# One reciprocal for three chunks in two layer norms, with rounding and scaling interleaved chunk by chunk, and a value product in two halves

### What is the reference?

```
def ln(x, s, b):
    m = mean(x, -1); v = mean((x - m) ** 2, -1)
    return (x - m) * rsqrt(v + 1e-6) * s + b

h = ln(ctx, n1_s, n1_b)                      # norm and projection
q, k, v = h @ wq.T + bq, h @ wk.T + bk, h @ wv.T + bv
x = ctx + softmax(q @ k.T / sqrt(8) + rel_bias) @ v @ w_out.T + b_out
h = ln(x, n2_s, n2_b)                        # context phase
memory = x + relu(h @ ff1.T + b1) @ ff2.T + b2
# target: self attention, then cross attention of 100 tokens on memory, feed-forward
y = y + softmax(qc @ kc.T / sqrt(8) + bias) @ vc @ wc.T + bc
# last: top 10 of 100 tokens by score, attention on ctx, written back
```

### What was edited?

In the two norms of the context, the variance matmul writes its three chunks to three groups of 32 partitions of one PSUM bank (only 32 columns of the mean matrix), so one root and one reciprocal of 96x484 serve all three chunks. A matmul with a 32x128 matrix with a single row of ones ("pick") then spreads each chunk's reciprocals over 128 partitions in PSUM, and the product reads them there. In norm and projection, VectorE does the first chunk's projection ahead of the reciprocal, the other two behind it, and then the three products; ScalarE takes the roundings of one chunk of batch b and the scale and shift of the same chunk of b+1 in turn. In the context phase, spreading uses two banks of the feed-forward and the mean's bank. In the cross attention the value product is issued in two halves: the second half of the step before stands between the two score halves, the first half of the same step behind them; the copy of a batch's result comes one step earlier. Everything else stays.

```diff
+def make_pick(dve, nc, pick, signal, first):
+
+    nc.vector.memset(pick[:, :], 0.0).then_inc(signal, 1)
+    dve.wait_ge(signal, first + 1)
+    for c in range(NC):
+        nc.vector.memset(pick[SUB * c:SUB * c + 1, :], 1.0).then_inc(signal, 1)
+
...
         sq = sb("sq", [128, NC, CH], fp32)
-        sd = sb("sd", [128, NC, CH], fp32)
+        sd = sb("sd", [SUB * NC, CH], fp32)
+        pick = sb("pick", [SUB * NC, 128], fp32)
...
+        r_ps = ctx.enter_context(nc.psum_tensor("r_ps", [128, NC, 512], fp32))
+        spread, picked = (nc.alloc_semaphore(f"p1_{n}") for n in ("spread", "picked"))
...
                     n, w = b * NC + c, CW[c]
                     pe.wait_ge(squared, done(n))
-                    pe.wait_ge(dev, bank_free(n))
-                    nc.tensor.matmul(var_ps[:, 0:w], m.mean_w[:, :], sq[:, c, 0:w], start=True, stop=True).then_inc(var, 1)
+                    if c == 0:
+                        pe.wait_ge(dev, b + 1)
+                    nc.tensor.matmul(var_ps[SUB * c:SUB * c + SUB, 0:CH], m.mean_w[:, 0:SUB], sq[:, c, 0:CH], start=True, stop=True).then_inc(var, 1)
+
+            def spread_deviation(b):
+                pe.wait_ge(recip, b + 2)
+                for c in range(NC):
+                    n, w = b * NC + c, CW[c]
+                    pe.wait_ge(scaled, slot_free(n))
+                    nc.tensor.matmul(r_ps[:, c, 0:w], pick[SUB * c:SUB * c + SUB, :], sd[SUB * c:SUB * c + SUB, 0:w], start=True, stop=True).then_inc(spread, 1)
 
             def project(b):
                 for c in range(NC):
...
+            pe.wait_ge(picked, 2 + NC)
             norm(0)
+            spread_deviation(0)
             pe.wait_ge(s_weights, 16)
             with hinted_loop(nc, pe, 0, B - 1) as b:
                 norm(b + 1)
                 project(b)
+                spread_deviation(b + 1)
             project(B - 1)
 
         @block.gpsimd
...
         def _(act):
-            for s in (dev, normed, q1, q2, k1, k2):
+            act.sem_inc(dev, 1)
+            for s in (normed, q1, q2, k1, k2):
                 act.sem_inc(s, NC)
 
             def deviate(b):
-                for c in range(NC):
-                    n, w = b * NC + c, CW[c]
-                    act.wait_ge(var, done(n))
-                    act.wait_ge(scaled, slot_free(n))
-                    nc.scalar.activation(sd[:, c, 0:w], var_ps[:, 0:w], ACT.Sqrt, bias=m.eps[:, 0:1]).then_inc(dev, 1)
-
-            def norm(b):
-                for c in range(NC):
-                    n, w = b * NC + c, CW[c]
-                    act.wait_ge(scaled, done(n))
-                    act.wait_ge(v_mm, slot_free(n))
-                    nc.scalar.activation(xn[:, c, 0:w], xc[:, c, 0:w], ACT.Identity, scale=m.column("e_n1s"), bias=m.column("e_n1b")).then_inc(normed, 1)
-
-            def split(b):
-                for c in range(NC):
-                    n, w = b * NC + c, CW[c]
-                    act.wait_ge(q_out, done(n))
-                    act.wait_ge(q_st[c], 48 * b + 48)
-                    nc.scalar.activation(qp[0][:, c, 0:w], q[:, c, 0:w], ACT.Copy).then_inc(q1, 1)
-                    act.wait_ge(k_out, done(n))
-                    act.wait_ge(k_st[c], 48 * b + 48)
-                    nc.scalar.activation(kp[0][:, c, 0:w], k[:, c, 0:w], ACT.Copy).then_inc(k1, 1)
-                    act.wait_ge(q_rest, done(n))
-                    nc.scalar.activation(qp[1][:, c, 0:w], q[:, c, 0:w], ACT.Copy).then_inc(q2, 1)
-                    act.wait_ge(k_rest, done(n))
-                    nc.scalar.activation(kp[1][:, c, 0:w], k[:, c, 0:w], ACT.Copy).then_inc(k2, 1)
+                n = b * NC + NC - 1
+                act.wait_ge(var, done(n))
+                act.wait_ge(spread, slot_free(n))
+                nc.scalar.activation(sd[:, :], var_ps[0:SUB * NC, 0:CH], ACT.Sqrt, bias=m.eps[0:SUB * NC, 0:1]).then_inc(dev, 1)
+
+            def norm(b, c):
+                n, w = b * NC + c, CW[c]
+                act.wait_ge(scaled, done(n))
+                act.wait_ge(v_mm, slot_free(n))
+                nc.scalar.activation(xn[:, c, 0:w], xc[:, c, 0:w], ACT.Identity, scale=m.column("e_n1s"), bias=m.column("e_n1b")).then_inc(normed, 1)
+
+            def split(b, c):
+                n, w = b * NC + c, CW[c]
+                act.wait_ge(q_out, done(n))
+                act.wait_ge(q_st[c], 48 * b + 48)
+                nc.scalar.activation(qp[0][:, c, 0:w], q[:, c, 0:w], ACT.Copy).then_inc(q1, 1)
+                act.wait_ge(k_out, done(n))
+                act.wait_ge(k_st[c], 48 * b + 48)
+                nc.scalar.activation(kp[0][:, c, 0:w], k[:, c, 0:w], ACT.Copy).then_inc(k1, 1)
+                act.wait_ge(q_rest, done(n))
+                nc.scalar.activation(qp[1][:, c, 0:w], q[:, c, 0:w], ACT.Copy).then_inc(q2, 1)
+                act.wait_ge(k_rest, done(n))
+                nc.scalar.activation(kp[1][:, c, 0:w], k[:, c, 0:w], ACT.Copy).then_inc(k2, 1)
 
             act.wait_ge(s_first, 16 * (3 + len(ROWV)))
             deviate(0)
-            norm(0)
+            for c in range(NC):
+                norm(0, c)
             with hinted_loop(nc, act, 0, B - 1) as b:
                 deviate(b + 1)
-                split(b)
-                norm(b + 1)
-            split(B - 1)
+                for c in range(NC):
+                    split(b, c)
+                    norm(b + 1, c)
+            for c in range(NC):
+                split(B - 1, c)
 
...
-            for s in (centred, recip, scaled, q_out, k_out, v_out):
+            dve.sem_inc(recip, 1)
+            for s in (centred, scaled, q_out, k_out, v_out):
                 dve.sem_inc(s, NC)
+            nc.vector.memset(sq[:, NC - 1, CW[NC - 1]:CH], 0.0).then_inc(picked, 1)
+            make_pick(dve, nc, pick, picked, 1)
             nc.vector.memset(v[:, :, :, :], 0.0).then_inc(v_zero, 1)
...
-                for c in range(NC):
-                    n, w = b * NC + c, CW[c]
-                    dve.wait_ge(dev, done(n))
-                    nc.vector.reciprocal(sd[:, c, 0:w], sd[:, c, 0:w]).then_inc(recip, 1)
-                    dve.wait_ge(recip, done(n))
-                    nc.vector.tensor_tensor(xc[:, c, 0:w], xc[:, c, 0:w], sd[:, c, 0:w], ALU.mult).then_inc(scaled, 1)
-
-            def project(b):
-                for c in range(NC):
+
+            def invert(b):
+                dve.wait_ge(dev, b + 2)
+                nc.vector.reciprocal(sd[:, :], sd[:, :]).then_inc(recip, 1)
+
+            def scale(b):
+                for c in range(NC):
+                    n, w = b * NC + c, CW[c]
+                    dve.wait_ge(spread, done(n))
+                    nc.vector.tensor_tensor(xc[:, c, 0:w], xc[:, c, 0:w], r_ps[:, c, 0:w], ALU.mult).then_inc(scaled, 1)
+
+            def project(b, chunks=range(NC)):
+                for c in chunks:
                     n, w = b * NC + c, CW[c]
...
             norm(0)
+            invert(0)
+            scale(0)
             edges()
             for b in range(B - 1):
                 norm(b + 1)
-                project(b)
+                project(b, (0,))
+                invert(b + 1)
+                project(b, (1, 2))
+                scale(b + 1)
...
+            pe.wait_ge(picked, 2 + NC)
+            wide = (f1_ps[:, 0, :], f1_ps[:, 1, :], mean_ps[:, :])
...
+                    if c == 0:
+                        pe.wait_ge(scaled, slot_free(n + NC - 1))
                     nc.tensor.matmul(mean_ps[:, 0:w], m.mean_w[:, :], x1[:, c, 0:w], start=True, stop=True).then_inc(mean, 1)
...
                     pe.wait_ge(squared, done(n))
-                    pe.wait_ge(dev, bank_free(n))
-                    nc.tensor.matmul(var_ps[:, 0:w], m.mean_w[:, :], sq[:, c, 0:w], start=True, stop=True).then_inc(var, 1)
+                    if c == 0:
+                        pe.wait_ge(dev, b + 1)
+                    nc.tensor.matmul(var_ps[SUB * c:SUB * c + SUB, 0:CH], m.mean_w[:, 0:SUB], sq[:, c, 0:CH], start=True, stop=True).then_inc(var, 1)
                 last_keys_values([1, 2])
+                pe.wait_ge(recip, b + 2)
+                pe.wait_ge(relu, b * (4 * NC) + 2)
+                pe.wait_ge(centred, done(b * NC + NC - 1))
+                for c in range(NC):
+                    nc.tensor.matmul(wide[c][:, 0:CW[c]], pick[SUB * c:SUB * c + SUB, :], sd[SUB * c:SUB * c + SUB, 0:CW[c]], start=True, stop=True).then_inc(spread, 1)
+                pe.wait_ge(scaled, done(b * NC + 1))
                 for c in range(NC):
...
-                for c in range(NC):
-                    n, w = b * NC + c, CW[c]
-                    act.wait_ge(var, done(n))
-                    act.wait_ge(scaled, slot_free(n))
-                    nc.scalar.activation(sd[:, c, 0:w], var_ps[:, 0:w], ACT.Sqrt, bias=m.eps[:, 0:1]).then_inc(dev, 1)
+                act.wait_ge(var, done(b * NC + NC - 1))
+                act.wait_ge(spread, slot_free(b * NC + NC - 1))
```

(64 more changed lines are left out.)

### What did one profiled run look like?

One profiled execution on the slowest core, in us unless ns is written; L12 is line 12 of the kernel. 1 busy time (PEld: TensorE's weight loads), 2 busy tenths in 40 slices (PEclk: granted clock), 3 DMA queues, 4 the chain that ended last, 5 costly groups with the idle time before them and its releaser, 6 DMA issues. The chain is left out here.

```text
span 4850.3 us, 186902 instructions
## 1 busy us (share of the span) xinstructions
PE 4345.4 (90%) x70786; PEld 2368.8 (49%) x70786; DVE 3651.7 (75%) x7506; ACT 3047.6 (63%) x5487; POOL 1359.4 (28%) x2290
## 2 busy tenths in 40 slices
PE   4549999999999999999999999999967785799968
PEld 2224555555555555555555555555523334544436
DVE  6749998998988998899899899889833334566522
ACT  2226887887887878888788788778743441134422
POOL 5562332323323323233232332323112213200000
PEclk6669999999999999999999999999989997689988
DMA  3541111111111111112111111111123323101012
GB/s 106 143 115 42 41 47 47 41 50 41 47 44 38 49 44 44 50 38 50 44 43 47 38 47 47 41 49 39 25 59 103 94 84 82 40 21 32 21 41 65
DMA packets 203967, 259.39 MB, mean 53 GB/s; under 512 B 121004, under 2 KB 162012, under 8 KB 203091
## 3 DMA queue, kind: packets, MB, share of 16 engines
q0 software_dynamic: 91136, 145.97, 11.7%
q1 hardware_dynamic: 112082, 102.51, 7.7%
HBM read 183.82 MB, written 61.86 MB: 51 GB/s over the span
## 5 line engine op out<-in xcount | busy, mean ns | idle before, releaser
L645 DVE CUSTOM_DVE_ANT_0 a_ps<-a_ps,strip 121x722 f32<-121x722 f32 (+1 forms) x3072 | 2746.5, 932 | 346.9 <-PE a_ps L696 228.9
L785 ACT ACTIVATE probs<-b_ps 121x482 f32<-121x482 f32 (+3 forms) x4608 | 2475.1, 572 | 676.3 <-PE b_ps L714 375.4
L711 PE MATMUL b_ps<-queries,keys 111*32 111x482 bf16 (+3 forms) x18432 | 1792.6, 368 | 40.0 <-PE o_ps L725 39.8
L696 PE MATMUL a_ps<-keys,queries 108*32 108x361 bf16 (+1 forms) x24576 | 1537.3, 322 | 57.3 <-DMA v_in<-d_v 29.6
L725 PE MATMUL o_ps<-probs,values 121*32 121x361 f32 x12288 | 1222.5, 467 | 1.8 <-ACT result L791 1.4
L696 PEld LDWEIGHTS a_ps<-keys,queries 108*32 108x32 bf16 (+1 forms) x24576 | 563.9, 96 | 645.8 <-DVE tops L645 370.9
L711 PEld LDWEIGHTS b_ps<-queries,keys 111*32 111x32 bf16 (+1 forms) x18432 | 542.6, 96 | 512.8 <-ACT probs L785 275.2
L714 PE MATMUL b_ps<-band,ident 96*32 96x284 bf16 (+44 forms) x8704 | 652.3, 246 | 0.0
L528 POOL DMA_DIRECT2D queries<-d_qp x384 | 223.8, 583 | 1246.4 <-PEq L755 1201.4
L725 PEld LDWEIGHTS o_ps<-probs,values 121*32 121x32 f32 x12288 | 373.9, 111 | 168.3 <-issue 2.1
L645 DVE DVE_READ_ACCUMULATOR2_ANT tops<- 121x1 f32 (+1 forms) x3072 | 434.3, 141 | 0.0
(11 more groups left out here) (250 smaller groups left out, 3434.2 us busy)
## 6 DMA issues: line engine op xcount, KB each, us to landing
band<-d_band POOLq DMA_DIRECT2D x128, 213.0 KB, 3.0
queries<-d_qp POOLq DMA_DIRECT2D x384, 67.7 KB, 2.6
keys<-d_kp POOLq DMA_DIRECT2D x384, 67.7 KB, 2.8
strip<-in_line POOLq DMA_DIRECT2D x48, 328.0 KB, 3.9
keys<-d_step POOLq DMA_DIRECT2D x128, 101.5 KB, 3.2
d_att<-result SPq DMA_DIRECT2D x512, 11.3 KB
d_vc<-c_vc SPq DMA_DIRECT2D x24, 257.1 KB
x_vals<-d_vc SPq DMA_DIRECT2D x8, 771.4 KB
```

The lines of the kernel that those rows point to most:

```text
L645: nc.vector.tensor_tensor_reduce(out=block_ps, in0=block_ps, in1=strip[i][0:rows, x0:x0 + HALF].rearrange("p (c x) -> p c x", c=2), scale= ...
L696: last = nc.tensor.matmul(a_ps[p:p + w, 2 * half + c, 0:KC], queries[j][0:A_ROWS, KT * t + p:KT * t + p + w], keys[j][0:A_ROWS, HALF * hal ...
L711: last = nc.tensor.matmul(b_ps[p:p + w, c, 0:QL[c]], keys[j][0:ROWS, KT * t + p:KT * t + p + w], queries[j][0:ROWS, QS[c]:QS[c] + QL[c]], ...
L785: nc.scalar.activation(probs[0:rows, t % 2, QS[c]:QS[c] + QL[c]], b_ps[0:rows, c, 0:QL[c]], ACT.Exp).then_inc(exp_out, 1)
```

### How fast was the old version?

| What | Value |
|---|---|
| median of 3 runs | 4859.56 us (4856.39 to 4865.3) |
| the profiled execution | 4851.99 us, its span 4850.3 us |
| busy share of the span | PE 90%, DVE 75%, ACT 63%, POOL 28% |
| norm and projection | 0 to about 316 us |
| encoder attention | about 324 to 3550 us |
| context phase, 8 batches | `c_x` update (L1014) first at 3621.4, last at 4009.9 us |
| cross attention, 96 steps | `x_probs` (L1596) first at 4268.0, last at 4624.3 us |
| 0.00:350.00, PE and DVE busy | 172.85 and 216.63 us |

### What was predicted before the run?

It took a chain through all four engines to bound each norm batch, and TensorE the cross attention's step. Gains of 16 + 34 + 25 = 75 us gave 4785 us, range 4752 to 4822.

### Did it help?

The kernel now needs 1.5% more time.

The changed kernel takes 4936.11 us (median of 5 runs, 4921.7 to 4946.05), the kernel before 4860.96 us (5 runs, 4856.39 to 4868.36): ratio 1.0154, interval 1.0133 to 1.0175. The prediction was 4785 us.

The account below looks back on a forecast made before the run.

Parts of the forecast that it names:

- The encoder attention, forecast as untouched: Encoder attention, the phase whose text stays the same: claimed to be untouched by the change, with no gain or loss.
- Norm and projection, 16 us forecast: Norm and projection: two reciprocals fewer save 6.4 us a batch, about 4 taken back; 2.5 us a batch stay, about 16 us.
- the alternation of roundings and scaling: Norm and projection, ScalarE: roundings behind the first product alternate with scale and shift; part of about 4 us taken back.
- Context phase, 34 us forecast: Context phase: first reciprocal to ReLU falls from 12.1 to about 8 us, gaining 4.2 us for each of 8 batches.
- Cross attention, 25 us forecast: Cross attention: half a product between score halves lets the fourth maximum overlap the second scores; 0.3 us net in 82 steps.
- The strongest way to a slower kernel: Exposed roundings and a dearer divided product outweigh the context's 34 us, about 4890 us; slower by over 0.2% had chance 0.03.
- exposed roundings: Norm and projection: alternation on ScalarE exposes all roundings of two chunks, 7 us a batch, 50 us over the phase.
- a dearer product: Cross attention: the divided value product costs 0.3 us a step in place of gaining it, 29 us.

### Why was the prediction wrong?

**Main cause.** The change adds 26 instructions to TensorE's program ahead of the encoder attention's loop, and that loop, unchanged in itself, then stands at a place in the instruction stream where its branch back takes 3.44 us in the median in place of 0.47. Each of the 30 turns back is 4.35 us longer on average: 3.0 by the branch, 0.6 by the granted clock, which fell to 1.2 of 2.4 GHz behind 14 of the 30 gaps, and 0.7 unresolved. The attention takes 3295.6 us in place of 3167.6. It is shown by what moves the loop alone: the kernel before with 26 idle semaphore increments ahead of the loop took 4996.45 us (4861.18 without), with the same 26 behind the loop 4864.02 us; the changed kernel with 230 increments more, so that the shift is 256 in all, took 4805.97 us with a branch of 0.45 us. That the branch waits for instructions is inferred, from the instruction queue (612 packets in place of 583) and from the short branch coming back after a shift of 256; which place gives which wait stays open.

**The encoder attention, forecast as untouched.** This is the step that failed. Its text, tiles and data are untouched; the place of its loop in TensorE's program is not. The term was put at 0, with no reason but that the text stays, and measured +128 us, over twice the 61.5 us that the phases with the changes gained.

**Norm and projection, 16 us forecast.** Measured 16.3 (the last projection output at 293.6 in place of 309.9 us). Two reciprocals fewer, 6.4 us a batch, less an estimated 4 us for the alternation of roundings and scaling, were to leave 2.5 us a batch. The total came true partly by luck: a batch's first reciprocal starts 1.9 us later in the first batch and 11.5 us earlier in the last, 1.9 us gained a batch, and 4.8 us more came behind the last reciprocal (37.5 us to the last output, 42.2 before). No run took the alternation out, so what it took back isn't shown.

**Context phase, 34 us forecast.** Measured 32.4 in the two profiled executions. Over all traces the phase takes 422.8 to 428.4 us with the old context phase and 387.9 to 393.2 with the new, about 36 less. The stretch from reciprocal to first ReLU was put at 8 us and took 7.4 to 8.3, 12.1 or 13.6 before.

**Cross attention, 25 us forecast.** Measured 12.8, half of it. The mechanism held in the 82 steps with maxima of a later batch: a plain step went from 3.68 to 3.34 us, and the stretch of these steps gained 21.7 us, since the step over each batch boundary lost 0.6. The term was mis-sized because the 14 steps without maxima were taken as free: they lost 8.9 us. There the two score halves ran side by side, eight matmuls in 1.19 us; with half a product between them, four take 0.94 us.

**The strongest way to a slower kernel** was looked for inside the changed phases: exposed roundings, +50 us, and a dearer product, +29, against the context's 34, about 4890 us (these three alone give 4905; 4890 needs the 16 us of the norm as well). The roundings did not come: that phase became 16.3 us shorter. The dearer product came only in the steps without maxima, 8.9 us. The sum of the changed phases was -61.5 us against -75 forecast, and the kernel still became slower, for a reason that no term held and no rival named. With the norm and projection phase alone put back as it was, the kernel took 4806.55 us against 4857.71 before: then the loop stands where it stood, and the branch takes 0.53 us.

### What carries over to other kernels?

A long unrolled loop on TensorE, here 4263 instructions, proved sensitive to what stands ahead of it in its engine's program: before an edit is judged, compare the branch back (its line in the trace) and the packets of the instruction queue with those of the kernel before. If an untouched phase has become slower while its operations keep their lengths, and "issue" has grown ahead of one matmul once a turn, move the loop before blaming the edit: here the changed kernel with its loop moved on by 230 instructions was 130 us better. And an interleaving that pays while three kinds of work share an engine should be checked for the steps in which one of them has run out.

### What did the runs show of the hardware that was not expected?

- The branch back of TensorE's long loop has at least three lengths for the same body, by place alone: medians of 0.45 to 0.53 us (the kernel before, also with 26 idle increments behind the loop; the changed kernel with norm and projection put back, or with 230 increments ahead of the loop), 1.47 us (the changed kernel with 176 ahead of it) and 3.44 to 3.48 us (the changed kernel, also with 64 ahead of it; the kernel before with 26 ahead of it). The slowest go with 611 or 612 instruction packets, the others with 582 or 583.
- TensorE's short loops do not show it: in the context phase the branch has a median of 216 ns before and 221 after, in norm and projection 228 and 225, though both stand elsewhere in the changed kernel. The Trainium skill, "Runtime: NRT & Kernel Launch", section "Instruction fetch mechanics", gives TensorE's instruction memory as 2048 instructions; a loop body of 4263 does not fit into that, the bodies of these two, about 300 and 110 to 130 instructions in the trace, do. The traces agree in that only the long loop's branch back takes 0.45 us or more.
- A gap of 3.15 us on a TensorE that had been at a granted clock of 1.00 was followed by a clock of 0.56 over the next 3.3 us; after the next gap, of 2.94 us, the clock stayed at 1.00. With a branch of 3.44 us it fell behind 14 of 30 gaps, and in the two other kernels with the loop in a slow place behind 19 and 23; with a branch of 1.47 us or less, behind none. A turn in which it fell was about 1.3 us longer than the others.
